# Three stores become two and the scratch layout is interleaved: how queries and keys reach the attention stacks

## The chip, the cores and the metric

One core of one Trainium2 chip runs the whole program. The metric is the device time of one execution in microseconds (us). The kernel before took 975.79 us in the median of three runs (975.61 to 980.48).

## The reference, cut to what matters

The program is a small network on 2048 tokens of width 128 (4 sequences of 512): two retention layers with feed-forward parts, a mixture of 8 experts (2 per token), a causal softmax attention of 16 heads of 8 channels, and the mixture of experts once more. Only the attention is touched:

```python
q = jnp.einsum('btd,hdk->bhtk', x, Wq)
k = jnp.einsum('btd,hdk->bhtk', x, Wk)
...
scores = jnp.einsum('bhqk,bhsk->bhqs', q, k) * scale
scores = jnp.where(causal, scores, -jnp.inf)
weights = jax.nn.softmax(scores, axis=-1)
```

## The kernel before, in words

The program is written by hand, without a planner: each engine has its own instruction stream, and semaphores order the streams. SyncE (SP) issues nearly all transfers, in program order, into one queue. TensorE is PE, VectorE DVE, ScalarE ACT, GpSimd POOL.

**Why there are stacks.** A head has only 8 channels, and the scores are wanted more exactly than bf16 gives. So each of q and k is split into three bf16 parts whose sum is the f32 value, and the nine products of parts are done in one matmul over 72 rows: `qst` holds the three q parts (24 rows) three times over, `kst` holds for block u of 24 rows the k parts rotated by u. Row 8i+d of a block is part i, channel d; a row has the 16 heads one behind the other, 512 tokens each, so 16 KB in bf16. Rows 72 to 74 of `qst` hold the negated row maxima in the second pass (below) and zeros in the first.

**How a stack is built** (`stacks(s)`, SP, L532 to L553, once per sequence, s = 0 to 3, into half b = s % 2 of both stacks). ACT writes q and k as part 0 (`qkp`, L1335). POOL takes the rest (L670), ACT rounds it to part 1 (L1340, counted in `q2_sb`), POOL makes part 2 (L672, counted in `q3_sb`). In `qkp` a partition is a head's channel. To get from 128 partitions to 24 rows of 16 KB the parts go through a scratch tensor in DRAM, `parts_dram[b, which, i]`, in which q has parts 0 to 2 and k has parts 0, 1, 2, 0, 1, so that every rotation of k is three neighbours. SP waits for `q2_sb`, stores parts 0 and 1 of q, of k, and of k again at places 3 and 4 (L539, three transfers), waits for `q3_sb`, stores part 2 of both (L542), waits until all four stores have landed (L543), and issues six loads (L551): for u = 0, 1, 2 one of q and one of k, each 24 rows of 16 KB. A small copy (L553) puts three rows of zeros in place. The seven count in `st_in[b]`.

**Who waits.** PE works in two passes over each group g of four heads (16 groups in all, 4 per sequence). `max_scores` (L1891, L1893) waits for `st_in` and computes scores whose row maxima DVE takes (L1208). PE turns the maxima (L1900), ACT copies them to `mxT` (L1527), and SP's `maxima(g)` stores them to DRAM (L623), waits for that store, and loads them into rows 72 to 74 of `qst` (L625). `exp_scores` (L1913, L1916) waits for `max_in`, counted by this load. PE does the maxima of two groups ahead of the first exponentials, and is two groups ahead from then on. SP's order is: stacks(0), stacks(1), maxima(0) to maxima(4), stacks(2), maxima(5) to maxima(8), stacks(3), maxima(9) to maxima(15). ACT waits for the stores of the stack before, before it overwrites part 0 (L1332).

Of the kernel before, what the change touches and what calls it, by code (L numbers as in the profile page):

```python
# [9 lines left out]
BF16 = mybir.dt.bfloat16  # L10
# [4 lines left out]
P = 128  # L15
# [4 lines left out]
L = TPS * P  # L20
LAYERS = 2
H = 16
# [12 lines left out]
NP3 = 3  # L35
# [168 lines left out]
def mixer_kernel(nc, a_x, a_const, a_decay, a_proj_w, a_proj_bc, a_proj_bq, a_kv_b, a_reto_w, a_reto_b, a_lng, a_lnb,  # L204
                 a_lnf, a_ffn1_w, a_ffn1_b, a_ffn2_w, a_ffn2_b, a_wqkv, a_wo, a_bo,
                 a_gate_w, a_w1, a_w3, a_w2, a_out):
    with ExitStack() as ctx:
        def sb(name, shape, dt=F32):
            return ctx.enter_context(nc.sbuf_tensor(name, shape, dt))
# [4 lines left out]
        def sem(name):  # L214
            return ctx.enter_context(nc.semaphore(name))
# [72 lines left out]
        qkp = sb("qkp", [P, NP3, 2, L], BF16)  # L288
        qst = sb("qst", [P, 2, H * L], BF16)
        kst = sb("kst", [P, 2, H * L], BF16)  # L290
# [67 lines left out]
        mxb = sb("mxb", [P, TPS, NP3, HG], BF16)  # L358
        rden = sb("rden", [P, 2, TPS, NG, 2])

        parts_dram = nc.dram_tensor("parts_dram", (2, 2, 5, P, L), BF16, kind="Internal").ap()
        rows_dram = nc.dram_tensor("rows_dram", (SPARE + P, XROW), F32, kind="Internal").ap()
        outs_dram = nc.dram_tensor("outs_dram", (FIRST + 2 * PICKS * ROWS, D), F32, kind="Internal").ap()
        amax_dram = nc.dram_tensor("amax_dram", (P, E), F32, kind="Internal").ap()
# [46 lines left out]
        parts_out = sem("parts_out")  # L411
        st_in = (sem("st_ina"), sem("st_inb"))
# [90 lines left out]
        def _(sp):  # L503
# [28 lines left out]
            def stacks(s):  # L532

                b = s % 2
                sp.wait_ge(q2_sb, s + 1)
                if s >= 2:
                    sp.wait_ge(st_in[b], 7 * 16 * (s // 2))
                for first, which in ((0, 0), (0, 1), (NP3, 1)):
                    sp.dma_start(parts_dram[b, which, first:first + 2].rearrange("i p n -> p i n"),  # L539
                                 qkp[:, 0:2, which, :]).then_inc(parts_out, 16)  # L540
                sp.wait_ge(q3_sb, s + 1)
                sp.dma_start(parts_dram[b, :, 2].rearrange("q p n -> p q n"), qkp[:, 2, :, :]).then_inc(parts_out, 16)  # L542
                sp.wait_ge(parts_out, 4 * 16 * (s + 1))  # L543

                if s >= 2:
                    sp.wait_ge(ex_ps, NV * (s - 1))
                for u in range(NP3):
                    r = slice(NP3 * HD * u, NP3 * HD * (u + 1))
                    for stack, which, first in ((qst, 0, 0), (kst, 1, u)):
                        part = parts_dram[b, which, first:first + NP3].rearrange("i p n -> (i p) n")  # L550
                        sp.dma_start(stack[r, b, :], part.rearrange("(k h) n -> k (h n)", h=H)).then_inc(st_in[b], 16)  # L551

                sp.dma_start(qst[KQ:KQ + NP3, b, :], qst[KQ + 8:KQ + 8 + NP3, b, :]).then_inc(st_in[b], 16)  # L553

# [86 lines left out]
            sp.dma_start(wo, a_wo).then_inc(in_att, 16)  # L641
            experts(0)
            stacks(0)
            stacks(1)
            for g in range(NG * SEQ):
                maxima(g)
                if g % NG == 0 and 1 <= g // NG < SEQ - 1:
                    stacks(g // NG + 1)
# [653 lines left out]
        def _(act):  # L1302
# [24 lines left out]
            def first_part(s, which, src):  # L1327

                if which == 0:
                    act.wait_ge(qg_sb, A)  # L1330
                    if s >= 1:
                        act.wait_ge(parts_out, 4 * 16 * s)  # L1332
                        act.wait_ge(qt_sb, s)
                for o in (qkf[:, which, :], qkp[:, 0, which, :]):
                    ins = nc.scalar.activation(o, src, ACT.Copy)  # L1335
                return ins
# [5 lines left out]
            def turn_queries_keys(c):  # L1342
                key = front_key("turn", c)
                turn(key[1], key[2], ring(*key)).then_inc(ring_sb, 1)
                q, k = (queries, keys) if c < A else (lambda c, src: first_part(c - A, 0, src),
                                                      lambda c, src: first_part(c - A, 1, src))
                q(c, ring("q", c)).then_inc(ring_sb, 1)
                k(c, ring("k", c)).then_inc(ring_sb, 1)
# [165 lines left out]
            def attention():  # L1514
                def run(uses):

                    for use in uses:
                        what, s = use[:2]
                        if what in ("max", "tr", "wo"):
                            continue  # L1520
                        n = PAIR[use]
                        act.wait_ge(pair_ps, n + 1)
                        src = PA[:, n % 2, :]
                        if what == "mx":
                            if s >= 1:
                                act.wait_ge(max_out, 16 * s)
                            ins = nc.scalar.activation(mxT, src[0:NP3 * HG, :], ACT.Copy)  # L1527
                        if what == "turn":
                            ins = turn(LNC, s, src)
                        if what == "mt":  # L1530
                            ins = turn(LNM2, s, src)
                        if what == "rt":
                            ins = keep_logits(1, s, src)
                        if what == "ct":
                            ins = keep_counts(1, s, src)
                        if what == "q":
                            ins = first_part(s, 0, src)
                        if what == "k":
                            ins = first_part(s, 1, src)
                        if what == "v":  # L1540
                            ins = values(s, src)
                        if what == "ao":
                            ins = nc.scalar.activation(aoT, src, ACT.Copy)
                        ins.then_inc(pair_sb[n % 2], 1)
                        if what == "v":
                            second_part(s)
# [526 lines left out]
```

## Time and profile before

| what | us |
|---|---|
| median of three runs | 975.79 |
| the profiled execution's own time | 975.61 |
| its span in the trace | 973.7 |
| PE busy | 708.3 |
| DVE busy | 582.6 |
| first stack load issued, first attention matmul | 519.77, 538.26 |
| first matmul of the exponentials (L1913) | 561.67 |

Times inside the trace are microseconds from the start of the span. The attention runs from about 515 to 800 us, between the two rounds of experts. In a row of the timeline the first number is the start, the second the duration; what stands in brackets is how long the engine was idle before it and what ended that. SPq rows are the issue of a transfer, not the transfer.

### The profile page before, as it was taken

Reading aid. Unit: us, or ns where it says so; the run is one execution under the profiler, and the core shown is the slowest. Engines: PE = TensorE matmul, PEld = TensorE weight load, DVE = VectorE, ACT = ScalarE, POOL = GpSimd, SP = SyncE. Lnnn points to the kernel's source line nnn. Section 1 sums busy time; section 2 is a strip of 40 time slices with the busy share of each in tenths; the row PEclk is TensorE's granted clock in tenths of the full one; section 3 lists DMA queues with packets and bytes.
Section 4 is the critical chain, followed back from the end, with each engine's and each line's share of the span. In section 5 each row is a group of like instructions: output and inputs, shape, how many; then the busy total and the mean of one; then the engine's idle time right before and its main releaser. Section 6 shows DMA issues by size and latency. Waiting matters only on the chain. (4 is left out here: it accounts for less than half of the span.)

```text
span 973.7 us, 19729 instructions
## 1 busy us (share of the span) xinstructions
PE 708.3 (73%) x6652; PEld 481.4 (49%) x6652; DVE 582.6 (60%) x1765; ACT 344.0 (35%) x597; POOL 327.1 (34%) x654
## 2 busy tenths in 40 slices
PE   1688889688997421999922699787877984299990
PEld 0355556345565321999811244443433442298990
DVE  7977834787814580677650666656548732366664
ACT  2223143334243410444314055354344461143340
POOL 0122210123342275577736000202212222366771
PEclk9999999799997555999956589989779995599996
DMA  9201199111020011555426500600600000154554
GB/s 209 78 23 44 46 213 172 55 46 65 24 59 1 11 52 50 155 164 162 142 92 153 133 4 3 144 3 20 146 6 15 13 16 8 50 159 135 158 155 137
DMA packets 99848, 80.89 MB, mean 83 GB/s; under 512 B 7663, under 2 KB 91698, under 8 KB 99010
## 3 DMA queue, kind: packets, MB, share of 16 engines
q1 hardware_dynamic: 95206, 70.25, 29.1%
q0 software_dynamic: 4544, 9.38, 2.9%
q8 instruction: 55, 0.90, 0.4%
q14 instruction: 43, 0.35, 0.1%
HBM read 54.44 MB, written 23.40 MB: 80 GB/s over the span
## 5 line engine op out<-in xcount | busy, mean ns | idle before, releaser
L1208 DVE TENSOR_REDUCE rmax<-PA 128x1 f32<-128x512 f32 (+3 forms) x256 | 120.7, 489 | 96.9 <-PE PA L1893 89.7
L751 POOL DMA_INDIRECT outs_dram<-va,ids x78 | 91.5, 1173 | 57.2 <-POOL ids L747 30.2
L736 POOL DMA_INDIRECT rows_dram<-va,idx x64 | 63.8, 997 | 123.4 <-DVE va L1091 105.6
L1850 PE MATMUL PC<-ffn_w,pm 128*128 128x128 f32 x624 | 88.3, 285 | 7.3 <-DMA ffn_w<-in_w 6.6
L1893 PE MATMUL PA<-kst,qst 96*128 96x512 bf16 (+3 forms) x256 | 85.0, 337 | 0.0
L1891 PE MATMUL PA<-mqb,idb 128*128 128x128 bf16 x256 | 60.7, 238 | 30.2 <-DMA qst<-qst 15.0
L1850 PEld LDWEIGHTS PC<-ffn_w,pm 128*128 128x128 f32 x624 | 76.5, 193 | 10.4 <-DMA ffn_w<-in_w 9.6
L1138 DVE SCALAR_TENSOR_TENSOR pm<-PB,invb,decay 128x512 f32<-128x512 f32 x78 | 58.0, 744 | 38.8 <-ACT decay L1474 38.1
L1618 PE MATMUL P<-const,xn 128*128 128x128 f32 x92 | 19.3, 346 | 80.1 <-ACT xn L1409 32.3
L704 POOL COPY va<-vs 128x128 f32<-128x128 f32 x32 | 12.9, 402 | 188.9 <-DVE vs L880 188.9
L1466 ACT ACTIVATE kv_b<-P 128x256 f16<-128x256 f16 x78 | 29.9, 383 | 129.7 <-PE P L1829 129.7
L1561 ACT ACTIVATE pm<-PB 128x1024 f32<-128x1024 f32 (+1 forms) x64 | 44.9, 702 | 80.5 <-PE PB L1916 80.5
L1891 PEld LDWEIGHTS PA<-mqb,idb 128*128 128x128 bf16 x256 | 25.7, 101 | 92.0 <-issue 43.6
L1840 PE MATMUL PA<-kv_b,pm 128*128 128x128 f16 x936 | 67.9, 224 | 0.3 <-issue 0.3
L1840 PE MATMUL PB<-kv_b,pm 128*128 128x128 f16 x936 | 67.5, 224 | 0.0
L1474 ACT ACTIVATE decay<-PA,invb 128x512 f32<-128x512 f32 x78 | 53.6, 687 | 29.6 <-PE PA L1840 29.0
L1840 PEld LDWEIGHTS PA<-kv_b,pm 128*128 128x128 f16 x936 | 58.3, 101 | 0.5 <-issue 0.4
L1840 PEld LDWEIGHTS PB<-kv_b,pm 128*128 128x128 f16 x936 | 58.0, 101 | 0.0
L1829 PE MATMUL P<-state,proj_w 128*128 128x128 f16 x156 | 22.2, 225 | 45.7 <-DMA proj_w<-rows_dram 28.6
L1618 PEld LDWEIGHTS P<-const,xn 128*128 128x128 f32 x92 | 12.8, 174 | 85.9 <-issue 70.0
L1129 DVE COPY pm<-wall 128x2048 f16 x78 | 54.9, 704 | 0.0
L1561 ACT ACTIVATE pm<-PC 128x1024 f32<-128x1024 f32 (+1 forms) x64 | 45.0, 703 | 24.3 <-PE PC L1916 24.0
(244 smaller groups left out, 1558.9 us busy)
## 6 DMA issues: line engine op xcount, KB each, us to landing
ffn_w<-in_w SPq DMA_DIRECT2D x78, 256.0 KB
rows_dram<-wall SPq DMA_DIRECT2D x1, 8385.0 KB, 47.0
X<-in_w SPq DMA_DIRECT2D x32, 256.0 KB, 2.9
proj_w<-rows_dram SPq DMA_DIRECT2D x78, 65.0 KB
qst<-parts_dram SPq DMA_DIRECT2D x12, 384.0 KB
kst<-parts_dram SPq DMA_DIRECT2D x12, 384.0 KB
parts_dram<-qkp SPq DMA_DIRECT2D x16, 256.0 KB, 2.7
X<-in_x SPq DMA_DIRECT2D x8, 256.0 KB, 5.4
```

The lines of the kernel that those rows point to most:

```text
L736: nc.gpsimd.indirect_dma_start(out=rows_dram, out_offset=bass.IndirectOffsetOnAxis(ap=idx[:, t, r:r + 1], axis=0), in_=xrow[:, t, :], in_o ...
L751: nc.gpsimd.indirect_dma_start(out=outs_dram, out_offset=bass.IndirectOffsetOnAxis(ap=ids[:, k % YB:k % YB + 1], axis=0), in_=ysb[:, k % Y ...
L1129: nc.vector.tensor_copy(wbuf[:, k % 2, :, :, :].rearrange("p i w n -> p (i w n)").unsqueeze(1), wall[:, bass.ds(e, 1), :, :, :].rearrange( ...
L1138: nc.vector.scalar_tensor_tensor(out=eT[:, k % 2, :, :].rearrange("p f n -> p (f n)"), in0=PB[:, k % 2, :], scalar=invb[:, k % 2:k % 2 + 1 ...
L1208: nc.vector.tensor_reduce(rmax[:, i, h % HG:h % HG + 1], PA[:, n % 2, 0:(i + 1) * P], AX_X, ALU.max).then_inc(pair_sb[n % 2], 1)
L1474: nc.scalar.activation(silu_a[:, k % 2, :], PA[:, k % 2, :], ACT.Silu, scale=invb[:, k % 2:k % 2 + 1]).then_inc(m1_si, 1)
L1561: nc.scalar.activation(pt[:, u % 4, :, 0:w], (PB, PC)[u % 2][:, :, 0:w], ACT.Exp, scale=SCALE).then_inc(ex_sb, 1)
L1618: ins = nc.tensor.transpose(bank[:, k * P:(k + 1) * P], xn[:, TPS * s + k, :], ident)
L1840: ins = mm(bank[:, k % 2, f * P:(f + 1) * P], wbuf[:, k % 2, part, w, f * P:(f + 1) * P], x16[:, k % 2, x * P:(x + 1) * P], start=i == 0, ...
L1850: ins = mm(PC[:, k % 2, 0:D], eT[:, k % 2, f, :], w2b[k % WB2][:, f, :], start=f == 0, stop=f == FB - 1)
L1891: mm(bank[:, i * P:w], idb[:, :], mqb[:, :], start=True, stop=False, skip_group_check=True)
L1893: mm(bank[:, 0:w], qst[0:KS, s % 2, o + i * P:o + w], kst[0:KS, s % 2, o:o + w], start=False, stop=True, skip_group_check=True).then_inc(p ...
```

## The change

The scratch tensor's order changes from [half][q or k][place][128][512] to [half][place][q or k][128][512]. With q and k of a part side by side, parts 0 and 1 of both go out in one store in place of two; the store of k at places 3 and 4 and the store of part 2 stay. So three stores a stack in place of four, and the counts on `parts_out` go from 4 to 3 per stack, on SP and on ACT. The six loads stay six, with the same bytes to the same rows, but their source is now written as three blocks (i) of 8 rows (k) of 16 KB, with a step between blocks of twice the block.

```diff
-        parts_dram = nc.dram_tensor("parts_dram", (2, 2, 5, P, L), BF16, kind="Internal").ap()
+        parts_dram = nc.dram_tensor("parts_dram", (2, 5, 2, P, L), BF16, kind="Internal").ap()
...
-                for first, which in ((0, 0), (0, 1), (NP3, 1)):
-                    sp.dma_start(parts_dram[b, which, first:first + 2].rearrange("i p n -> p i n"),
-                                 qkp[:, 0:2, which, :]).then_inc(parts_out, 16)
+                sp.dma_start(parts_dram[b, 0:2].rearrange("i q p n -> p (i q) n"),
+                             qkp[:, 0:2, :, :].rearrange("p i q n -> p (i q) n")).then_inc(parts_out, 16)
+                sp.dma_start(parts_dram[b, NP3:5, 1].rearrange("i p n -> p i n"),
+                             qkp[:, 0:2, 1, :]).then_inc(parts_out, 16)
                 sp.wait_ge(q3_sb, s + 1)
-                sp.dma_start(parts_dram[b, :, 2].rearrange("q p n -> p q n"), qkp[:, 2, :, :]).then_inc(parts_out, 16)
-                sp.wait_ge(parts_out, 4 * 16 * (s + 1))
+                sp.dma_start(parts_dram[b, 2].rearrange("q p n -> p q n"), qkp[:, 2, :, :]).then_inc(parts_out, 16)
+                sp.wait_ge(parts_out, 3 * 16 * (s + 1))
...
-                    for stack, which, first in ((qst, 0, 0), (kst, 1, u)):
-                        part = parts_dram[b, which, first:first + NP3].rearrange("i p n -> (i p) n")
-                        sp.dma_start(stack[r, b, :], part.rearrange("(k h) n -> k (h n)", h=H)).then_inc(st_in[b], 16)
+                    q = parts_dram[b, 0:NP3, 0].rearrange("i (k h) n -> i k (h n)", h=H)
+                    k = parts_dram[b, u:u + NP3, 1].rearrange("i (k h) n -> i k (h n)", h=H)
+                    sp.dma_start(qst[r, b, :], q).then_inc(st_in[b], 16)
+                    sp.dma_start(kst[r, b, :], k).then_inc(st_in[b], 16)
...
-                        act.wait_ge(parts_out, 4 * 16 * s)
+                        act.wait_ge(parts_out, 3 * 16 * s)
```

## Rows read from the trace of the kernel before

**Rows 1.** PE's waits in the attention (505 to 800): total, times, longest.
```profile
PE PA L1891 <- DMA qst<-qst: 15.0, 1, 15.0
PE PB L1913 <- DMA qst<-max_dram: 11.5, 2, 6.3
```

**Rows 2.** SP's own waits, 510 to 800.
```profile
SPq L625 <- DMA max_dram<-decay: 50.2, 16, 15.2
...
SPq L551 <- DMA parts_dram<-qkp: 16.8, 4, 11.0
SPq L542 <- POOL qkp L672: 2.9, 4, 0.8
```

**Rows 3.** Timeline of SP's issues, stacks 0 and 1 and the first maxima.
```profile
515.33 1.42 SPq L539 DMA_DIRECT2D parts_dram<-qkp  x3
517.53 0.36 SPq L542 DMA_DIRECT2D parts_dram<-qkp  x1
519.77 0.36 SPq L551 DMA_DIRECT2D qst<-parts_dram  x1
...
526.74 1.45 SPq L539 DMA_DIRECT2D parts_dram<-qkp  x3
528.94 0.36 SPq L542 DMA_DIRECT2D parts_dram<-qkp  x1
540.33 0.32 SPq L551 DMA_DIRECT2D qst<-parts_dram  x1
...
552.98 0.30 SPq L623 DMA_DIRECT2D max_dram<-decay  x1
559.03 0.23 SPq L625 DMA_DIRECT2D qst<-max_dram  x1
```

**Rows 4.** Timeline of POOL and PE at the same stacks.
```profile
515.38 2.12 POOL L672 TENSOR_TENSOR qkp<-R,qkp 128x1024 bf16<-128x1024 f32 x1 [1.17 <-ACT qkp L1340]
...
538.26 0.26 PE L1891 MATMUL PA<-mqb,idb 128*128 128x128 bf16 x1 [15.03 <-DMA qst<-qst]
...
561.67 0.42 PE L1913 MATMUL PB<-mkb,idb 128*128 128x128 bf16 x2
```

**Rows 5.** Timeline of SP and PE at stack 2.
```profile
616.16 0.32 SPq L551 DMA_DIRECT2D qst<-parts_dram  x1
...
619.55 0.38 SPq L623 DMA_DIRECT2D max_dram<-decay  x1
634.54 0.23 SPq L625 DMA_DIRECT2D qst<-max_dram  x1
636.25 0.40 PE L1913 MATMUL PB<-mkb,idb 128*128 128x128 bf16 x2 [6.34 <-DMA qst<-max_dram]
```

**Rows 6.** Transfers by line, the whole program: size of each.
```profile
qst<-parts_dram SPq DMA_DIRECT2D x12, 384.0 KB
kst<-parts_dram SPq DMA_DIRECT2D x12, 384.0 KB
parts_dram<-qkp SPq DMA_DIRECT2D x16, 256.0 KB, 2.7
```

**Rows 7.** Packets of stack 2's loads, 616.5 to 633; the queue's line has packets, MB, share of 16 engines.
```profile
DMA packets 244, 2.44 MB, mean 148 GB/s; under 512 B 85, under 2 KB 96, under 8 KB 96
...
q1 hardware_dynamic: 243, 2.42, 68.9%
```

**Rows 8.** Stages: PE, PEld, DVE, ACT, POOL busy, granted clock, DMA share, GB/s.
```profile
531.00:535.00 4.00, 0.00 (x0) 0.00 (x0) 0.00 (x0) 1.53 (x4) 1.77 (x9) 0.50 0.74 152
526.80:530.00 3.20, 0.00 (x0) 0.00 (x0) 0.00 (x0) 1.45 (x4) 2.87 (x5) 0.50 0.97 223
...
636.00:640.00 4.00, 3.75 (x15) 1.81 (x16) 1.29 (x2) 1.35 (x2) 0.00 (x0) 0.50 0.00 0
```

**Rows 9.** Packets at the end of the 24-row copy of L638, 273.6 to 274.6.
```profile
DMA packets 10, 0.05 MB, mean 49 GB/s; under 512 B 7, under 2 KB 7, under 8 KB 7
...
q1 hardware_dynamic: 10, 0.05, 11.9%
```

**Rows 10.** Packets of the three-row copy of L553, 556.0 to 556.4.
```profile
DMA packets 19, 0.05 MB, mean 136 GB/s; under 512 B 11, under 2 KB 16, under 8 KB 16
...
q1 hardware_dynamic: 19, 0.05, 65.1%
```

**Rows 11.** Packets at the very start of stack 0's loads, 520.6 to 521.9.
```profile
DMA packets 21, 0.34 MB, mean 265 GB/s; under 512 B 0, under 2 KB 0, under 8 KB 0
...
q1 hardware_dynamic: 21, 0.34, 111.9%
```

## The prediction, made before the changed kernel ran

> **What bounds the kernel now.** I read the list of who waited for whom first, limited to the attention, because only that stage is touched. PE has two kinds of wait there that a stack can cause [rows 1]: 15.0 us before its first attention matmul, until the small copy behind stack 0's loads has landed, and two waits of 6.3 us at the longest for the reload of the row maxima. SP's own waits come next [rows 2]: it waited 50.2 us in all for the store of the maxima, once 15.2 us, and 16.8 us for the stores of the parts, once 11.0 us. The timelines say why. Stack 0's loads are issued from 519.77, PE starts at 538.26, so the loads are the whole of that wait [rows 3, 4]. Stack 1's stores are issued by 528.94, but its loads only at 540.33 [rows 3]: the stores wait in the queue until stack 0's loads have drained. The maxima of group 0 are stored at 552.98 and reloaded only at 559.03, behind stack 1's loads, and PE's first exponential matmul is at 561.67, without an idle gap [rows 3, 4]. At stack 2 the store of the maxima is issued at 619.55, right behind the loads, the reload at 634.54, and PE stands idle for 6.34 us [rows 5]. Stack 3 repeats it (the second of the two waits in rows 1). So the loads of the stacks, through one queue that serves in order, are on the path four times; the stores are not, or only behind the loads.
>
> **How a load runs now.** A load is 384 KB [rows 6], 24 rows of 16 KB. While only loads run, the share of the 16 transfer engines is 0.74 and the rate 152 GB/s; while stack 1's stores of 128 rows run beside them it is 0.97 [rows 8]. So a load works on 12 engines and four stand idle. The packets agree [rows 7]: 244 packets, of which 244 − 96 = 148 are of 16 KB (6 × 24 of the loads, 3 of the copy, one other), and 85 are tiny: one per engine and transfer, 6 × 12 for the loads, 3 for the copy, 12 for the store of 12 rows of maxima make 87, of which two fall outside the window. Twelve is the largest number up to 16 that divides 24. The queue's packets took 68.9% × 16 × 16.5 us = 181.9 us; over 147, 1.24 us each. An engine has 144 / 12 = 12 of them per stack: 14.9 us.
>
> **The change, part by part.**
>
> *One store fewer.* Three issues of L539 take 1.42 us [rows 3], so one of them about 0.47 us. It is hidden: L542 is issued at 517.53, when POOL's L672 (515.38 + 2.12 = 517.50) has ended [rows 3, 4], and SP waited for POOL at all four stacks, 2.9 us in all [rows 2]. With one issue fewer that wait only grows. The bytes are the same, 16 stores of 256 KB become 4 of 512 and 8 of 256 [rows 6], the outer count stays 128 partitions, and 1 KB is still the longest run in the scratch tensor. Bounds: 0 to 0.5 us gained per stack, and I take 0. The counts on `parts_out`, on SP and ACT, cost nothing; no wait is added.
>
> *The loads' shape.* The destination still has 24 rows, but the source is now three blocks of 8 rows, and blocks no longer touch, so it can't be walked as 24 equal steps. A transfer is cut into equal shares for the engines, and the same cut must fall on both sides. A source whose outermost count is 3 can be cut into three along it, and the destination's 24 rows into three with it. I expect three engines per load in place of twelve. Nothing in the trace shows a transfer whose two sides differ in their outer count; it shows only that 24 rows gave 12 engines and not 16 [rows 7, 8], a number that follows the count of the access and not of the bytes.
>
> The Trainium skill, "DMA: Bandwidth & Descriptors", section "Why a DMA increments its semaphore by 16 and not by 1", states the same as a rule: the number of engines is the largest up to 16 that divides the outermost count of both sides. By it 24 and 24 give 12, as the trace has it, and 3 and 24 give 3; it speaks against this change.
>
> Then an engine has 144 / 3 = 48 packets of 16 KB per stack, and all six loads sit on the same three engines, one behind the other. What a packet takes there is the open cost. The lower end is the tail of another 24-row copy, with few packets left in flight: 11.9% × 16 × 1.0 us = 1.90 us for three packets of 16 KB (with 7 tiny ones), 0.63 us each [rows 9]. The upper end is that the packets stay as slow as today, 1.24 us [rows 7]; three at once, on three adjacent rows, took up to 65.1% × 16 × 0.4 us = 4.17 us with 16 small ones, at most 1.39 us each [rows 10]. I take 0.63: three engines, each in a block of 8 rows of its own, are nearer to few packets far apart [rows 9] than to three neighbouring rows [rows 10] or to twelve engines in 24 rows.
>
> The Trainium skill, "SBUF — State Buffer", section "Door 1: The DMA port swizzle", says that four neighbouring partitions share a port and that blocks of four lie on different ports. By it twelve engines at two rows each are two to a port, which fits a packet of 1.24 us beside one of 0.63, and three engines at eight rows each would share none; but three engines in one block of four should then take 1.9 us each, and rows 10 have at most 1.4, so I give the rule only half of my trust.
>
> Per stack: 48 × 0.63 − 14.9 = 30.2 − 14.9 = 15.3 us more.
>
> *Where it is paid.* Stack 0: PE's wait of 15.0 us becomes 30.3, paid in full. Stack 1: its stores have a share on the three busy engines, so they land 15.3 us later than 540.3, at 555.6; its loads take 15.3 us more; the store of the maxima has a share on these engines too, so the reload at 559.03 moves by 30.6, and the first exponentials from 561.67 to about 592. PE's two groups of maxima ahead end 15.3 us later, so PE is idle for the other 15.3, a wait that was not there. In-order SP holds maxima(0) behind the wait for the parts as well, but the queue is the later of the two. Stacks 2 and 3: the reload waits behind the loads now [rows 5], so PE's two waits of 6.3 us become 21.6 each. All four are paid: 4 × 15.3 = 61 us. Against this nothing is saved. The granted clock is at its lower level (0.50, which is 1.2 GHz) when these waits end, at stack 0 as at stack 2 [rows 8], so longer waits bring hardly a fall that is not there now.
>
> The profiled execution took 975.6 us (0.2 below the median of the runs): 975.6 + 61 = 1037 us. With the pace of a packet between 0.60 and 0.80, as one or two neighbours disturb it, a stack costs 13.9 to 23.5 more, so the forecast's own range is 1031 to 1070.
>
> **The rivals.**
>
> *The same shape, slow packets.* Three engines, and a packet takes 1.24 us as today: 48 × 1.24 − 14.9 = 44.6 per stack, 4 × 44.6 = 178, 1154 us. For it: rows 10, three packets alone in flight at about that pace. Against it: today's pace comes with twelve engines at work in the same 24 rows, and rows 9 have twice the pace with few.
>
> *Nothing changes.* The count of engines follows the destination's 24 rows alone, or the source is walked in 24 pieces by the issuing side whatever its blocks. Then loads run as today, and the issue saved is hidden under L672: 975.6 us. For it: the destination is unchanged, and the trace shows no transfer that decides. Against it: the source would have to be cut inside a block at places that the outer step does not name.
>
> *Faster.* Twelve engines stay, and the new layout speeds the reads: rows of q and of k that are loaded one behind the other now lie beside each other. The first 21 packets of stack 0 took 111.9% × 16 × 1.3 us = 23.3 us, 1.11 us each [rows 11], so the pace is not fixed. If all went so, a stack's loads take 13.3 us in place of 14.9; stack 1's gain is lost, since PE reaches the exponentials with no gap [rows 4], so 3 × 1.6 = 5 us: 971 us. It decides for "faster" from a packet below 1.11 us with twelve engines. Against it: over a whole stack the pace is 1.24 [rows 7], and nothing in the order of blocks changes how many rows are written at once.
>
> **How the numbers follow.** Three engines at the quick pace 0.64, three engines at a slow pace 0.12, nothing changes 0.18, faster 0.06. The likeliest gives 1037 us. Its own range is 1031 to 1070. To leave out no more than two in ten, the range reaches down over "nothing changes": 974 to 1070 leaves out the slow pace and most of "faster". A measurement of this kernel tells a change of about 0.5% (4.9 us) from none: faster 0.06, the same 0.18, slower 0.76.
>
> **What would show each step.** The packets of a stack's loads: tiny ones down from 12 to 3 per load, DMA share at about 3 / 16 = 0.19 and some 80 GB/s for 30 us after the loads are issued. In the waits: L1891 for the copy of zeros at 30 us; L1913 for the reload of the maxima three times, 15, 22 and 22 us; SP's L551 waiting up to 26 us for the parts. L539 twice per stack, and SP's wait for L672 longer by 0.5. The prediction is wrong if the share stays at 0.74 (then "nothing changes" or "faster"), and its size is wrong if the share is 0.19 but the rate far from 80 GB/s; it is wrong in place if stack 1's delay is not paid by a new wait of PE.

## The result, and the profile after

The changed kernel took 1040.35 us in the median of four runs (1033.72 to 1045.54), the kernel before 978.13 us in the median of its four. The ratio is 1.0635, with a 95% interval of 1.0589 to 1.0681: slower by 62 us. The forecast was 1037 us, 61 us more than before. One more execution of the changed kernel, at a granted clock of 0.545, took 1295.15 us and is in none of these figures. The profiled execution took 1039.77 us, with a span of 1038.0 us; 64.3 us of span (1038.0 − 973.7) are to be accounted for.

The lines that answer to [rows 1] and [rows 2] are PE's and SP's waits in the attention of the changed kernel (total, times, longest). The change adds two lines to the file above PE's code, so L1891, L1913 and L625 of before are L1893, L1915 and L627 here.

```profile
PE PB L1915 <- DMA qst<-max_dram: 58.6, 3, 22.7
PE PA L1893 <- DMA qst<-qst: 29.5, 1, 29.5
...
SPq L627 <- DMA max_dram<-decay: 92.2, 16, 28.5
SPq L552 <- DMA parts_dram<-qkp: 20.3, 4, 14.4
SPq L543 <- POOL qkp L674: 3.7, 3, 1.3
```

PE's first wait went from 15.0 to 29.5 us, and its waits for the reload of the maxima from 11.5 us in two to 58.6 us in three. The third, new one is the wait at stack 1. That SP's wait for the parts is 14.4 us and not longer is owed to another line of the timeline (start, duration of the issue). It answers to [rows 3]:

```profile
520.12 0.83 SPq L552 DMA_DIRECT2D qst<-parts_dram  x1
...
529.84 12.13 SPq L543 DMA_DIRECT2D parts_dram<-qkp  x1
556.39 0.71 SPq L552 DMA_DIRECT2D qst<-parts_dram  x1
...
568.90 0.34 SPq L625 DMA_DIRECT2D max_dram<-decay  x1
589.99 0.25 SPq L627 DMA_DIRECT2D qst<-max_dram  x1
```

The issue of stack 1's last store alone held SP for 12.13 us (0.36 us before), while stack 0's loads were still running on their three engines. It cost nothing, since SP's next step is to wait for these stores, and 556.39 is 16.1 us behind the 540.33 of before.

PE's first matmul of the attention, its first exponentials, and the reload at stack 2 and stack 3 answer to [rows 4, 5]:

```profile
554.18 0.26 PE L1893 MATMUL PA<-mqb,idb 128*128 128x128 bf16 x1 [29.52 <-DMA qst<-qst]
...
591.66 0.40 PE L1915 MATMUL PB<-mkb,idb 128*128 128x128 bf16 x2 [13.85 <-DMA qst<-max_dram]
...
681.94 0.40 PE L1915 MATMUL PB<-mkb,idb 128*128 128x128 bf16 x2 [22.05 <-DMA qst<-max_dram]
...
775.07 0.40 PE L1915 MATMUL PB<-mkb,idb 128*128 128x128 bf16 x2 [22.71 <-DMA qst<-max_dram]
```

And the packets of stack 2's loads, 647.5 to 679, which answer to [rows 7], with the stage row (busy times, granted clock, DMA share, GB/s) of the same stretch:

```profile
DMA packets 193, 2.44 MB, mean 77 GB/s; under 512 B 33, under 2 KB 45, under 8 KB 45
...
q1 hardware_dynamic: 192, 2.42, 18.8%
...
647.00:679.00 32.00, 12.69 (x107) 7.05 (x106) 9.69 (x33) 5.39 (x10) 3.23 (x16) 0.72 0.19 76
```

193 − 45 = 148 packets of 16 KB as before, but 33 tiny ones in place of 85: 6 × 3 for the loads, 3 for the copy of zeros, 12 for the maxima. The share is 0.19, three of sixteen. A packet took 18.8% × 16 × 31.5 us = 94.8 us over 147, 0.64 us, half of what it took before.

The ledger is worked out from three stages of the attention. Before, they run from the first exponentials to the reload at stack 2, from there to the reload at stack 3, and to the end. The first two starts are in [rows 4, 5], the third is this row; the stage rows are cut up to 0.5 us beside them:

```profile
711.25 0.39 PE L1913 MATMUL PB<-mkb,idb 128*128 128x128 bf16 x2 [5.12 <-DMA qst<-max_dram]
...
561.20:636.20 75.00, 63.80 (x535) 32.15 (x533) 48.79 (x125) 37.40 (x56) 7.46 (x18) 0.93 0.20 49
636.20:711.30 75.10, 59.68 (x465) 30.27 (x466) 44.63 (x132) 33.21 (x55) 15.26 (x26) 0.86 0.23 56
711.30:800.00 88.70, 78.62 (x691) 39.58 (x692) 56.89 (x180) 48.35 (x82) 14.39 (x28) 0.95 0.04 11
```

After, the same three:

```profile
591.60:682.00 90.40, 63.38 (x533) 31.99 (x534) 48.11 (x124) 36.84 (x55) 7.50 (x18) 0.86 0.11 41
682.00:775.00 93.00, 61.39 (x464) 31.32 (x464) 43.18 (x132) 33.12 (x55) 15.32 (x26) 0.78 0.12 45
775.00:867.00 92.00, 81.17 (x692) 40.68 (x693) 56.90 (x180) 48.27 (x82) 14.47 (x28) 0.91 0.04 11
```

By the starts of the matmuls, 591.66 − 561.67 = 30.0 us were lost up to the first exponentials (stacks 0 and 1), then (681.94 − 591.66) − (636.25 − 561.67) = 15.7 (stack 2) and (775.07 − 681.94) − (711.25 − 636.25) = 18.1 (stack 3). The last stage, which has no stack, took 3.2 us more, and what follows the attention (from 800.0 before, 867.0 after) 171.0 us in place of 173.7. 30.0 + 15.7 + 18.1 + 3.2 − 2.7 = 64.3. The last two terms are not shown to come of the change (under "The clock" below).

### The profile page after: what moved, and what is told of

Read it like the earlier page. It is cut to its first block and busy times, and to the rows that moved or that the text cites. A ratio compares the mean times of both kernels' runs of the same rounds, so it can differ in the third digit from the quotient of the medians.

```text
span 1038.0 us, 19725 instructions
## 1 busy us (share of the span) xinstructions
PE 710.9 (68%) x6652; PEld 481.9 (46%) x6652; DVE 582.1 (56%) x1765; ACT 344.1 (33%) x597; POOL 332.4 (32%) x654
## 5 line engine op out<-in xcount | busy, mean ns | idle before, releaser
L753 POOL DMA_INDIRECT outs_dram<-va,ids x78 | 96.4, 1236 | 52.9 <-POOL ids L749 26.4
L1893 PE MATMUL PA<-mqb,idb 128*128 128x128 bf16 x256 | 61.5, 241 | 44.8 <-DMA qst<-qst 29.5
L1893 PEld LDWEIGHTS PA<-mqb,idb 128*128 128x128 bf16 x256 | 26.1, 102 | 108.6 <-issue 59.7
L1468 ACT ACTIVATE kv_b<-P 128x256 f16<-128x256 f16 x78 | 29.9, 384 | 130.6 <-PE P L1831 130.6
L1915 PE MATMUL PB<-mkb,idb 128*128 128x128 bf16 x128 | 18.7, 229 | 59.8 <-DMA qst<-max_dram 58.6
```

What stands on the lines that cost most here:

```text
L753: nc.gpsimd.indirect_dma_start(out=outs_dram, out_offset=bass.IndirectOffsetOnAxis(ap=ids[:, k % YB:k % YB + 1], axis=0), in_=ysb[:, k % Y ...
L1468: nc.scalar.activation(x16[:, k % 2, :], ring_bank[k % 2][:, 0:D].bitcast(F16), ACT.Copy).then_inc(xt_sb, 1)
L1893: mm(bank[:, i * P:w], idb[:, :], mqb[:, :], start=True, stop=False, skip_group_check=True)
```

## The experiments

The theory: the outermost counts of the two sides of a transfer set how many engines carry it, the change takes a load from 12 to 3, and this is paid at all four stacks. The rivals: the new layout's gaps slow the reads; the merged store has a part in it; only some stacks are paid. Each ratio below is to the kernel before on the same chip; its median there was 978.4 us beside b_view, a_six, a_cut3 and new01, and 984.6 to 984.7 us beside the others. So kernels of different groups are compared by their ratios.

**The notation alone, without gaps (b_view).**

```diff
-                        part = parts_dram[b, which, first:first + NP3].rearrange("i p n -> (i p) n")
-                        sp.dma_start(stack[r, b, :], part.rearrange("(k h) n -> k (h n)", h=H)).then_inc(st_in[b], 16)
+                        part = parts_dram[b, which, first:first + NP3].rearrange("i (k h) n -> i k (h n)", h=H)
+                        sp.dma_start(stack[r, b, :], part).then_inc(st_in[b], 16)
```

> The kernel before with its old layout and four stores; only the source of the six loads is written as three blocks of 8 rows, as in the change, though in this layout the blocks touch. Theory (the number of engines is the largest up to 16 that divides the outermost count of both sides as they are written): 3 engines per load, DMA share 0.19 during the loads, PE's first wait 29 to 30 us, about 1040 us. Rival (the gaps between blocks slow the reads): no gaps here, so 12 engines, share 0.74, 978 us. If touching blocks are joined before the transfer is issued, both give 978 us and the packets show 12 engines; then this run says nothing of the gaps.

978.92 us, ratio 0.9989 (0.9953 to 1.0025): no change. Its packets at stack 2's loads, 616 to 632.5:

```profile
DMA packets 242, 2.44 MB, mean 148 GB/s; under 512 B 84, under 2 KB 94, under 8 KB 94
```

84 tiny packets, so 12 engines. The rule in the form in which it was written down, by the counts as they are written, had 3 engines and 1040 us, and is refuted; blocks that touch count as one run of 24 rows. The notation is harmless; it is the step between blocks that keeps the 3 outermost. Of the gaps themselves this run says nothing, as its expectation had allowed.

**More gaps, more blocks (a_six).** The scratch tensor has blocks of four rows, so a load's source is six uniform blocks. The stores, now eight a stack, and the counts follow.

```diff
-        parts_dram = nc.dram_tensor("parts_dram", (2, 5, 2, P, L), BF16, kind="Internal").ap()
+        parts_dram = nc.dram_tensor("parts_dram", (2, 5, 2, 2, P // 2, L), BF16, kind="Internal").ap()
...
-                    q = parts_dram[b, 0:NP3, 0].rearrange("i (k h) n -> i k (h n)", h=H)
-                    k = parts_dram[b, u:u + NP3, 1].rearrange("i (k h) n -> i k (h n)", h=H)
+                    q = parts_dram[b, 0:NP3, :, 0].rearrange("i a (k h) n -> (i a) k (h n)", h=H)
+                    k = parts_dram[b, u:u + NP3, :, 1].rearrange("i a (k h) n -> (i a) k (h n)", h=H)
```

> The scratch layout is [half][place][2][q or k][64][512]: the source of a load is six uniform blocks of 4 rows with a gap after each, so there are more gaps than in the change; eight stores a stack in place of three, of 64 partitions each. Theory: 6 engines, each with 24 packets of 16 KB per stack. With four rows to an engine no two engines are in one block of four rows, so the pace stays 0.61 us: 14.7 us a stack, as with 12 engines at 1.24; with about 1.3 us more for the issue of stores at three stacks 978 + 4 = 982 us, DMA share 0.37 during the loads. Rival A (pace follows the rows, not the sharing: 1.24 us with more than three engines): 29.8 us a stack, about 1040 us. Rival B (the gaps slow the reads, whatever the engines): 1040 us or more, with packets longer than 0.61 us.

991.75 us, ratio 1.0132 (1.0093 to 1.0170). Stack 2's loads, 627 to 643, and a stage of them:

```profile
DMA packets 202, 2.34 MB, mean 146 GB/s; under 512 B 49, under 2 KB 60, under 8 KB 60
...
q1 hardware_dynamic: 201, 2.32, 34.6%
...
630.00:640.00 10.00, 7.91 (x63) 4.62 (x62) 5.82 (x23) 2.51 (x5) 0.56 (x3) 0.95 0.39 166
```

49 tiny packets are 6 × 6 and some 13 of the small transfers: six engines, at a share of 0.39. Over the whole of the loads they moved 146 GB/s, and the twelve engines of before 148 [rows 7]; in a stretch without stores it is 166 here and was 152 there [rows 8]. A packet took 34.6% × 16 × 16 us = 88.6 us over 142, 0.62 us. So six engines at 0.62 us a packet are worth twelve at 1.24, and the gaps do not slow the packets. The 13 us over the kernel before are more than the 4 expected. SP's stores of stack 0, its first load, and PE's waits:

```profile
518.35 1.35 SPq L541 DMA_DIRECT2D parts_dram<-qkp  x2
...
525.71 0.86 SPq L557 DMA_DIRECT2D qst<-parts_dram  x1
...
PE PB L1920 <- DMA qst<-max_dram: 19.1, 2, 10.9
...
PE PA L1898 <- DMA qst<-qst: 17.1, 1, 17.1
```

A store of 64 partitions took SP 0.6 us to issue, so the loads start 525.71 − 518.35 = 7.4 us after the first store, where it was 4.4 before [rows 3]: 3 us more and not 1.3. PE's waits are 2.1 and 7.6 us longer than in [rows 1], 9.7 of the 13; the rest is open.

**Twelve blocks (a_twelve).** As the last, with blocks of two rows and sixteen stores a stack, whose code is not shown.

```diff
-        parts_dram = nc.dram_tensor("parts_dram", (2, 5, 2, P, L), BF16, kind="Internal").ap()
+        parts_dram = nc.dram_tensor("parts_dram", (2, 5, 4, 2, P // 4, L), BF16, kind="Internal").ap()
```

> The scratch layout is [half][place][4][q or k][32][512]: the source of a load is twelve uniform blocks of 2 rows, with a gap after each; sixteen stores a stack of 32 partitions each. Theory: 12 engines again, two rows each and so two engines in each block of four rows: packets of 1.24 us, share 0.74, 15 to 16 us for a stack's loads as in the kernel before, although the layout has more gaps than the changed one. The time is longer than before only by the issue of twelve more stores, about 6 us at stacks 0, 2 and 3: some 18 us, 996 us. Rival (gaps slow the reads): loads of 30 us or more.

998.15 us, ratio 1.0170 (1.0072 to 1.0267), where 18 us over before was expected. The ratio says 17, but with two runs only the interval goes from 7 to 26 us. The loads, 632 to 648, and a stage of them:

```profile
DMA packets 232, 2.24 MB, mean 140 GB/s; under 512 B 85, under 2 KB 96, under 8 KB 96
...
q1 hardware_dynamic: 231, 2.22, 68.0%
...
635.00:645.00 10.00, 5.69 (x26) 3.02 (x26) 3.55 (x16) 0.13 (x1) 2.69 (x14) 0.61 0.75 149
```

Twelve engines again, and 68.0% × 16 × 16 us = 174 us over 136 packets, 1.28 us each: the rate of before, with four times the gaps of the change. The layout is cleared. That the time is longer than before goes with the later start of the loads behind sixteen stores: PE's waits are 1.3 and 11.1 us longer than in [rows 1].

```profile
PE PB L1920 <- DMA qst<-max_dram: 22.6, 2, 12.0
...
PE PA L1898 <- DMA qst<-qst: 16.3, 1, 16.3
```

**Eight engines in eight rows (a_cut3).** The changed kernel, each load as three; the counts on `st_in` follow.

```diff
-                    sp.dma_start(qst[r, b, :], q).then_inc(st_in[b], 16)
-                    sp.dma_start(kst[r, b, :], k).then_inc(st_in[b], 16)
+                    for i in range(NP3):
+                        ri = slice(NP3 * HD * u + HD * i, NP3 * HD * u + HD * (i + 1))
+                        sp.dma_start(qst[ri, b, :], q[i]).then_inc(st_in[b], 16)
+                        sp.dma_start(kst[ri, b, :], k[i]).then_inc(st_in[b], 16)
```

> The changed kernel with each load issued as three loads of 8 rows (18 loads a stack). Theory of the engines: outermost count 8 on both sides, 8 engines, one row each, 18 packets an engine and stack. For the pace three cases: as many engines slow each other as lie in the same four rows (four here, 4 x 0.61 = 2.44 us): 44 us a stack, 978 + 4 x 29 = 1094 us; as three neighbouring rows did (1.2 to 1.39 us): 22 to 25 us a stack, 1006 to 1018 us; by the number of engines at work alone (8, between 0.61 and 1.24, about 0.9 us): 16 us a stack, 982 us. DMA share about 0.5 in all three.

1075.59 us, ratio 1.1000 (1.0953 to 1.1047): more engines than the change has, and slower still. Stack 2's loads, 667 to 700, and a stage of them:

```profile
DMA packets 249, 1.99 MB, mean 60 GB/s; under 512 B 124, under 2 KB 128, under 8 KB 128
...
q1 hardware_dynamic: 248, 1.97, 52.3%
...
670.00:700.00 30.00, 10.54 (x82) 5.59 (x81) 7.51 (x27) 3.06 (x6) 3.21 (x16) 0.66 0.53 61
```

The share of 0.53 is about eight of sixteen. 52.3% × 16 × 33 us = 276 us over 121 packets, at most 2.3 us each, as the tiny packets' time is in it. Of the three cases only the first is near: four engines in the same four rows, 2.44 us and a kernel of 1094 us expected. The ratio makes it 98 us over before, where 116 was expected. So the pace of a packet follows how many engines write into the same four rows: one, 0.62 to 0.64 us (a_six, the change); two, 1.24 to 1.28 us (before, a_twelve); four, 2.3 us (here). The number of engines alone does not set it, as eight are slower than twelve. But a rival is left. In these runs an engine's share of a load is 8, 4, 2 or 1 neighbouring rows of the source as well as of the destination, so they do not separate writing into shared blocks of rows from reading the source in shorter runs. [Rows 10], three engines in one block at 1.39 us at most, fit neither well.

**Only stacks 0 and 1 changed (new01).**

```diff
+        parts_old = nc.dram_tensor("parts_old", (2, 2, 5, P, L), BF16, kind="Internal").ap()
...
+                if s < 2:
...
+                else:
+                    for first, which in ((0, 0), (0, 1), (NP3, 1)):
+                        sp.dma_start(parts_old[b, which, first:first + 2].rearrange("i p n -> p i n"),
+                                     qkp[:, 0:2, which, :]).then_inc(parts_out, 16)
...
+                    if s >= 2:
+                        q = parts_old[b, 0, 0:NP3].rearrange("i (k h) n -> (i k) (h n)", h=H)
+                        k = parts_old[b, 1, u:u + NP3].rearrange("i (k h) n -> (i k) (h n)", h=H)
```

> The change for stacks 0 and 1 alone; stacks 2 and 3 use a second scratch tensor in the old layout, with the old stores and loads. Theory (all four stacks are paid, 15 to 16 us each): half of the 62 us, 1009 us (1005 to 1013); PE waits 29.5 us before L1893 and 15 us at the first reload, and 6.3 us twice at stacks 2 and 3. Rival (stack 1 is hidden behind PE's two groups of maxima, and the rest of the loss comes in stacks 2 and 3): 978 + 15 = 993 us.

1011.76 us, ratio 1.0340 (1.0300 to 1.0381): 33 us, about half of the change's 62 (31 expected), and not the 15 of the rival. PE's waits:

```profile
PE PA L1904 <- DMA qst<-qst: 29.9, 1, 29.9
PE PB L1926 <- DMA qst<-max_dram: 28.0, 3, 14.0
```

29.9 us at stack 0, 14.0 at stack 1, and 14.0 for stacks 2 and 3 together, where before had 11.5.

**The merged store split again (a_store4, a_store4b beside after2).** The counts on `parts_out` go back to 4.

```diff
-                sp.dma_start(parts_dram[b, 0:2].rearrange("i q p n -> p (i q) n"),
-                             qkp[:, 0:2, :, :].rearrange("p i q n -> p (i q) n")).then_inc(parts_out, 16)
+                for q in range(2):
+                    sp.dma_start(parts_dram[b, 0:2, q].rearrange("i p n -> p i n"),
+                                 qkp[:, 0:2, q, :]).then_inc(parts_out, 16)
```

> The changed kernel with the merged store split into two again (four stores a stack), so the loads' shape is the only difference from before. Theory (the store saved is hidden behind POOL's part 2): the same as the changed kernel, 1040 us within 0.3%. Rival (the merged store is worth its issue, 0.5 us a stack, or costs something by its 4 KB runs): 1042 us, or less than 1038.

> The changed kernel once more, beside the next run on the same chip, to compare the two. Theory: ratio to the kernel before 1.06, engines 3, packets 0.61 us.

> The changed kernel with four stores a stack again, beside the changed kernel. Theory (the saved store is hidden behind POOL's part 2): medians within 0.3%, 3 us. Rival (it is worth 0.5 us a stack): 2 us slower than the changed kernel, which this can't tell from none either; only a difference over 3 us would speak against the theory.

The ratios are 1.0588 (1.0534 to 1.0642) for four stores in the first group, 1.0608 (1.0530 to 1.0686) for the change and 1.0631 (1.0545 to 1.0718) for four stores in the second; the change's own first ratio was 1.0635. The medians beside each other, 1040.9 and 1043.0 us, differ by 2.1 us, and by the ratios the sign of the difference is not the same in both groups. The intervals reach 5 to 8 us to either side, and the rival's worth was 2 us: none can be measured, and that it is exactly nothing isn't shown. SP's wait for POOL (L543 in the change, L544 with four stores) was 3.0 and 1.9 us in all: about 1 us of the issue saved turns up as waiting.

**The loads of stacks 2 and 3 after the next maxima (b_late, and b_late1 with stack 1 too).** The stall at these stacks is in the kernel before as well, so I asked whether the queue's order makes it.

```diff
-            stacks(0)
-            stacks(1)
+            put(0)
+            take(0)
+            put(1)
+            take(1)
             for g in range(NG * SEQ):
                 maxima(g)
                 if g % NG == 0 and 1 <= g // NG < SEQ - 1:
-                    stacks(g // NG + 1)
+                    put(g // NG + 1)
+                if g % NG == 1 and 1 <= g // NG < SEQ - 1:
+                    take(g // NG + 1)
```

`put` is the part of `stacks` up to the last store, `take` the rest; b_late1 leaves out take(1) above and drops the `1 <=` in the last condition.

> The kernel before; only SP's order differs: the loads of stacks 2 and 3 (not their stores) are issued after the maxima of group 5 (9) in place of before them, so the maxima's store no longer stands behind the loads in the queue. Theory (the stall at stacks 2 and 3 is the queue's order): the two waits of 6 us before L1913 go, the loads end about 4 us later than now and are needed only at the next group, 978 - 12 = 966 us. Rival (the loads are the bound wherever they stand): the wait comes back one group later, behind the store of the maxima of group 6 (10), and the time stays at 976 to 978 us.

> As the one before, and stack 1's loads too are issued after the maxima of group 1. Theory (in the kernel before, stack 1's loads are hidden to the last microsecond behind PE's two groups of maxima): nothing further, 966 us. Rival (the reload behind stack 1's loads does delay the first exponentials): some us less than the one before, at most 2.5 us.

972.67 us, ratio 0.9865 (0.9819 to 0.9910), and 971.44 us, 0.9843 (0.9791 to 0.9894). Of PE's waits for a stack or a reload only one is left in b_late:

```profile
PE PA L1899 <- DMA qst<-qst: 14.8, 1, 14.8
```

1.35% of 984.7 us is 13 us (9 to 18 by the interval) for the expected 12. The move of stack 1's loads adds nothing that can be measured, as the theory had it.

**The same order with the slow loads (a_late).** The edit of b_late on the changed kernel.

> The changed kernel with the same move of the loads of stacks 2 and 3. Theory (three engines need 31 us, more than a group's 14 us): the wait moves to the next group, where the store of the maxima of group 6 stands behind what is left of the loads, 14 to 15 us in place of 22 twice; 1040 - 15 = 1025 us. Rival (the loads are hidden once they are out of the way): both waits go, 1040 - 44 = 996 us.

1029.22 us, ratio 1.0446 (1.0392 to 1.0500), against 1.0608 to 1.0635 for the change: some 16 to 19 us less, for the 15 expected. The place was not the expected one:

```profile
PE PA L1901 <- DMA qst<-qst: 48.3, 3, 30.6
PE PB L1923 <- DMA qst<-max_dram: 16.6, 3, 14.5
```

PE no longer waits at stacks 2 and 3 for the maxima's reload (16.6 − 14.5 = 2.1 us for both), but for the stack itself, 48.3 − 30.6 = 17.7 us for the two: loads of 31 us are longer than the group that could hide them.

**A faster version (b_best).** b_late1, and stack 0's loads as two halves of the columns, the first with a semaphore of its own on which PE's first two groups wait.

```diff
+            def half(i):
+                c = slice(i * H * L // 2, (i + 1) * H * L // 2)
+                done = (st_half, st_in[0])[i]
...
+                        sp.dma_start(stack[r, 0, c], part.rearrange("(k h) n -> k (h n)", h=H)[:, c]).then_inc(done, 16)
...
-                    pe.wait_ge(st_in[s % 2], 7 * 16 * (s // 2 + 1))
+                    if g < 2:
+                        pe.wait_ge(st_half, 7 * 16)
+                    else:
+                        pe.wait_ge(st_in[s % 2], 7 * 16 * (s // 2 + 1))
```

> The kernel with the late loads of stacks 1 to 3, and stack 0's loads issued as two halves of the columns, heads 0 to 7 first, with a semaphore of their own, so PE starts its first two groups after half the loads. Theory (PE's 14 to 15 us before its first attention matmul are the length of stack 0's loads): the wait falls by 7.5 us and all that follows with it, 971 - 7 = 964 us. Rival (packets of 8 KB are slower per byte, or the next thing is late): the wait falls by less than 5 us or the time stays at 971 us.

The ratio is 0.9778 (0.9656 to 0.9899): faster than both kernels, by some 22 us over before. The size is uncertain, 10 to 34 us by the interval: the four runs lie in two pairs, 952.71 and 953.00, 966.31 and 967.49 us, and what parts them is open. The profiled one is the fastest. PE's only wait for a stack there:

```profile
PE PA L1916 <- DMA kst<-parts_dram: 6.7, 1, 6.7
```

14 to 15 us became 6.7. That the halves add to b_late1's gain rests on this wait; the intervals of the two ratios overlap.

## Why the prediction was right, point by point

- *Three engines per load.* Right. The forecast named three tiny packets per load, a share of 0.19 and some 80 GB/s; the trace has 6 × 3 of them, 0.19 and 76 GB/s. The count follows the outermost counts in all five shapes that ran: 24 with 24 gives 12, 3 with 24 gives 3, 6 gives 6, 12 gives 12, 8 gives 8. The Trainium skill, "DMA: Bandwidth & Descriptors", section "Why a DMA increments its semaphore by 16 and not by 1", states this rule, and every run here agrees with it once blocks that touch are taken as one (b_view).
- *0.63 us a packet.* Right: 0.64 measured. The choice between 0.63 and 1.24 was the whole size of the forecast. The Trainium skill, "SBUF — State Buffer", section "Door 1: The DMA port swizzle", says that four neighbouring partitions share a port; 0.62 to 0.64, 1.24 to 1.28 and 2.3 us with one, two and four engines in such a block agree with it, though they would agree with short reads of the source as well (a_cut3). The prediction's "blocks of four lie on different ports" holds for the 24 rows of one load; by the same section blocks 32 partitions apart share a port again. The half of my trust that I kept back because of [rows 10] was not needed for the number, but those rows are still faster than three times 0.62 us and stay unexplained.
- *15.3 us a stack, four times.* Right in kind, and near in size. Stacks 0 and 1 cost 30.0 us for 30.6, and the first exponentials ran at 591.66 for "about 592". Stack 2 cost 15.7 us and stack 3 18.1. PE's waits for the reload were 13.85, 22.05 and 22.71 us for 15, 21.6 and 21.6. The prediction took both waits of before as 6.3 us, but [rows 1] have 11.5 us for the two; the second was 5.12, so it grew by 17.6 us at stack 3, more than a stack's 15.3. new01 shows that stacks 0 and 1 carry half.
- *Nothing from the saved store.* Nothing measurable, as forecast. SP's wait for POOL was to grow by 0.5 us at each stack; it grew from 2.9 to 3.7 us in all.
- *The clock.* The forecast was that longer waits bring hardly a fall of the clock. The granted clock fell from 0.93, 0.86 and 0.95 in the three stages of the attention to 0.86, 0.78 and 0.91. In the first two that lies inside the waits: the stages grew by 15.7 and 18.1 us, PE's waits in them by 22.05 − 6.34 = 15.7 and 22.71 − 5.12 = 17.6. In the last stage PE was busy for 81.17 us in place of 78.62 with the same matmuls, and the stage took 3.2 us more. That this comes of the change is not shown, as other executions speak against it. Here is the same stage in a second profiled execution of the changed kernel (after2), and in b_view, which loads on twelve engines as before:

```profile
776.20:863.80 87.60, 76.97 (x691) 39.03 (x692) 56.75 (x180) 48.22 (x82) 14.37 (x28) 0.97 0.04 11
...
711.10:802.50 91.40, 81.28 (x691) 40.86 (x692) 57.00 (x180) 48.40 (x82) 14.40 (x28) 0.92 0.04 11
```

  The changed kernel has 87.6 us at 0.97 here, the kernel without slow loads 91.4 us at 0.92. From the stack 3 reload to the end of the program it is 262.4 us before and 267.1 in b_view, 263.0 and 260.5 us in the two executions of the change. So no run shows this step wrong. That 3.2 and −2.7 us nearly cancel in the ledger is luck.
- *SP's wait for the parts.* This step missed in its place. I had put the wait at up to 26 us. It was 14.4 us, and the rest was the held issue of 12.13 us. The time at which SP went on was right: 556.39 for 555.6.

## What to carry to other kernels

Look at the outermost count of both sides of a transfer before changing a layout to save a store: one store less, hidden anyway, was bought with loads on three engines in place of twelve. In these runs the count of engines was not enough, and what mattered as much was how many neighbouring rows each had to itself: six engines with four rows each moved 146 GB/s, twelve with two each 148, eight with one each 60. And where a small urgent transfer waits for a large one in the same queue, issue it first: the order alone gave 13 us here (b_late), with not a byte changed.

## What the runs showed that was not expected

- The issue of a transfer can stand for long: 12.13 us for one store behind loads on three engines (0.36 us otherwise). It stood as long in the second profiled execution (12.05 us) and in new01 (12.50 us), and for at most 0.80 us behind the loads on eight engines (a_cut3). What holds it is open. An engine with other work behind such an issue would lose that time.
- The issue of a load with gaps in its source took SP 0.67 to 0.83 us, before 0.29 to 0.63 us; the 31 us of the loads themselves hid it here.
- Eight engines were slower than three: packets of 2.3 us and 61 GB/s in a_cut3, 0.64 us and 76 GB/s in the change. Whether the shared rows of the destination or the short runs of the source do it is open.
